# Row maxima of causal scores: the mask moves from TensorE products into VectorE's row maximum, and a sign check changes its source

**Trace summary.** The page is one execution under the profiler, slowest core; times in us unless marked ns, Lnnn a source line. Parts: engine busy times, 40 slices in busy tenths (PEclk is TensorE's granted clock), DMA queues, the critical chain, the costliest instruction groups (busy, mean ns, idle before and its releaser), DMA issues.

```text
span 2139.6 us, 25304 instructions
## 1 busy us (share of the span) xinstructions
PE 1926.9 (90%) x9818; PEld 1357.8 (63%) x9818; DVE 1314.8 (61%) x1403; ACT 891.5 (42%) x1191; POOL 478.7 (22%) x362
## 2 busy tenths in 40 slices
PE   4789888999999962799899999999999999989997
PEld 0344446666666642577677776777776777666776
DVE  5476767666466559577567468467478467577100
ACT  4646654577577660351361530261430261432000
POOL 0013442778667800000000011100011100011110
PEclk8889998799899986899999999999999999999999
DMA  7547357999999723456558558667568667658676
GB/s 263 163 111 219 118 156 170 307 315 292 324 272 317 244 83 144 172 212 257 206 210 318 190 172 254 208 250 293 189 174 248 212 246 278 239 163 231 159 174 134
DMA packets 156283, 464.72 MB, mean 217 GB/s; under 512 B 34176, under 2 KB 34816, under 8 KB 138752
## 3 DMA queue, kind: packets, MB, share of 16 engines
q1 hardware_dynamic: 123568, 324.16, 47.8%
q0 software_dynamic: 30432, 128.46, 19.4%
q10 hardware_dynamic: 2160, 10.43, 1.4%
HBM read 323.79 MB, written 139.20 MB: 216 GB/s over the span
## 4 chain that ended last, share of the span: by engine, by line
PE 42%; DMA 7%; DVE 7%; ACT 4%; issue 2%; SPq 0%; POOLq 0%; POOL 0%; DVEq 0%; ACTq 0%
PE ps L1946 15%; PE ps L1756 8%; PE ps L1758 7%; PE ps L1757 7%; DMA sign_h<-sign_h_scratch 5%; DMA up<-up_s_scratch 2%; PE ps L1815 1%; PE ps L1824 1%; ACT L1975 1%; DVE Y L2272 1%; PE ps L1865 1%; PE ps L1853 1%; PE ps L1776 1%; DVE hidden L2221 0%; DVE hidden L2218 0%
## 5 line engine op out<-in xcount | busy, mean ns | idle before, releaser
L1946 PE MATMUL ps<-XH,sign_h 128*128 128x512 f32 x768 | 309.2, 403 | 18.3 <-DMA sign_h<-sign_h_scratch 13.3
L1946 PE MATMUL ps<-XL,sign_h 128*128 128x512 f32 x768 | 302.3, 394 | 0.0
L1296 DVE TENSOR_REDUCE maxes<-ps 128x1 f32<-128x512 f32 (+3 forms) x384 | 191.3, 551 | 108.7 <-PE ps L1088 69.8
L1200 ACT ACTIVATE probs<-ps 128x512 f32<-128x512 f32 (+3 forms) x384 | 178.4, 490 | 116.7 <-PE ps L1115 91.0
L1756 PE MATMUL ps<-ZH,up 128*128 128x512 f32 x512 | 204.5, 399 | 15.6 <-DVE ZL L2301 8.9
L1758 PE MATMUL ps<-ZH,up 128*128 128x512 f32 x512 | 200.5, 392 | 0.0
L1757 PE MATMUL ps<-ZL,up 128*128 128x512 f32 x512 | 200.4, 391 | 0.0
L1946 PEld LDWEIGHTS ps<-XH,sign_h 128*128 128x128 f32 x768 | 146.0, 190 | 66.7 <-DMA sign_h<-sign_h_scratch 17.5
L1946 PEld LDWEIGHTS ps<-XL,sign_h 128*128 128x128 f32 x768 | 146.1, 190 | 31.6 <-issue 1.9
L1669 POOL DMA_DIRECT2D out<-product_scaled x64 | 55.9, 873 | 446.1 <-DVE product_scaled L2370 446.1
L1130 PE MATMUL ps<-probs,values 128*32 128x512 f32 (+3 forms) x768 | 136.2, 496 | 0.0
(11 more groups left out here) (366 smaller groups left out, 4203.5 us busy)
## 6 DMA issues: line engine op xcount, KB each, us to landing
sign_h<-sign_h_scratch SPq DMA_DIRECT2D x256, 256.0 KB, 4.2
up<-up_s_scratch SPq DMA_DIRECT2D x58, 1024.0 KB, 6.2
proj<-proj_s_scratch SPq DMA_DIRECT2D x58, 640.0 KB, 3.9
X<-in_x_read POOLq DMA_DIRECT2D x16, 1024.0 KB, 9.0
xn_scratch<-X SPq DMA_DIRECT2D x16, 1024.0 KB, 14.6
sign_raw<-in_sign SPq DMA_DIRECT2D x32, 512.0 KB, 8.5
sign_h_scratch<-sign_high SPq DMA_DIRECT2D x32, 512.0 KB, 7.3
up_s_scratch<-weight_split SPq DMA_DIRECT2D x16, 1024.0 KB, 5.8
```

What stands on the lines that cost most here:

```text
L1200: eng.activation(PT[p % NPT][:, e, 0:w], ps[:, score_bank(v, p, e), 0:w], ACT.Exp, scale=HD ** -0.5).then_inc(ex.sem, ex.unit)
L1296: eng.tensor_reduce(MAXES[:, e, q, k0 // T:k0 // T + 1], ps[:, ring_bank(n, ("max", m)), 0:w], AX.X, ALU.max).then_inc(mx_read.sem, mx_rea ...
L1946: mm = eng.matmul(ps[:, sign_bank(m)], s[q][:, f], x[:, n], start=n + w == 0, stop=n == NF - 1 and w == len(operands) - 1, skip_group_chec ...
```

**Starting point.**

- time, median of 3 runs: 2141.85 us (2139.91 to 2142.38)
- span of the profiled execution: 2139.6 us
- TensorE matmul busy: 1926.9 us, 90%
- VectorE busy: 1314.8 us, 61%
- ScalarE busy: 891.5 us, 42%
- GpSimd busy: 478.7 us, 22%

**Reference program.**

```python
scores = jnp.einsum('bqhd,bkhd->bhqk', q, k) / np.sqrt(HD)
mask = jnp.tril(jnp.ones((l, l), dtype=bool))
scores = jnp.where(mask, scores, jnp.float32(-1e+30))
p = jax.nn.softmax(scores, axis=-1)
o = jnp.einsum('bhqk,bkhd->bqhd', p, v)
...
x = x + tanh(g_xattn) * layer(layernorm(x))
x = x + tanh(g_ffn) * einsum('bsi,io->bso', layernorm(x), sign) * softplus(scale)
```

**Patch.** The mask products of the maxima go (those of the scores stay). VectorE handles a piece that touches the diagonal with one instruction that adds a wide mask (zeros, then the causal block) and takes the row maximum; it also writes the masked scores to SBUF. The signs are no longer split by GpSimd: the raw tile is stored for the block phase, and ScalarE sums the lower 16 bits of the raw values, in the same turn in which they arrive. The next load of a sign tile waits for that sum and for the store. In the block phase the low parts, and now the high ones too, are made only by the program of the set flag, and SyncE's program is in two versions as well.

```diff
-        SIGN_H, SIGN_L = ([sb(f"sign_{k}{a}", [P, HF, P], F32R) for a in range(2)] for k in ("high", "low"))
+        WIDE_MASK, MASKED = sb("wide_mask", [P, T]), [sb(f"masked_scores{a}", [P, T]) for a in range(3)]
...
+                def load_sign(e, n):
+                    past(eng, judged, n - 1, e + 1)
+                    past(eng, sign_out[e], n - 1)
                     eng.dma_start(SIGN[e][:], io["sign"][n:n + 1, :, e * HF:(e + 1) * HF].rearrange("a p f o -> (a p) f o")
                                   ).then_inc(sign_in[e].sem, sign_in[e].unit)
...
                 def store_weights(e, n):
-                    eng.wait_ge(probed.sem, probed.at(n, 2 * e + 2))
+                    eng.wait_ge(sign_in[e].sem, sign_in[e].at(n))
...
-                def probe(n, e):
-                    eng.wait_ge(sign_in[e].sem, sign_in[e].at(n))
-                    past(eng, sign_out[e], n - 1)
-                    eng.tensor_tensor(SIGN_H[e][:], SIGN[e][:], ONE[:].unsqueeze(2).to_broadcast([P, HF, P]), ALU.mult).then_inc(probed.sem, probed.unit)
-                    eng.wait_ge(probed.sem, probed.at(n, 2 * e + 1))
-                    past(eng, judged, n - 1, e + 1)
-                    eng.tensor_tensor(SIGN_L[e][:], SIGN[e][:], SIGN_H[e][:].bitcast(F32), ALU.subtract).then_inc(probed.sem, probed.unit)
...
                     for e in range(2):
-                        probe(n, e)
                         cut_weights(n, e)
...
-                    diag = k0 + w == (q + 1) * P
-                    mm = eng.matmul(ps[:, bank, 0:w], ST[0][n % 3][0:STACK, e, q * P:(q + 1) * P], ST[1][n % 3][0:STACK, e, k0:k0 + w],
-                                    start=True, stop=not diag, skip_group_check=True)
-                    if diag:
-                        mm = eng.matmul(ps[:, bank, w - P:w], t["ident_r"][:], t["masks_r"][:, 1], start=False, stop=True,
-                                        skip_group_check=True)
-                    mm.then_inc(mx.sem, mx.unit)
+                    eng.matmul(ps[:, bank, 0:w], ST[0][n % 3][0:STACK, e, q * P:(q + 1) * P], ST[1][n % 3][0:STACK, e, k0:k0 + w],
+                               start=True, stop=True, skip_group_check=True).then_inc(mx.sem, mx.unit)
...
-                    eng.activation(SIZE[:], SIGN_L[e][:].rearrange("p f o -> p (f o)").bitcast(F32), ACT.Abs,
+                    eng.activation(SIZE[:], SIGN[e][:].rearrange("p f o -> p (f o)").bitcast(I16)[:, 0::2], ACT.Abs,
...
-                        if front(n - 1) and p in JUDGE_AT:
-                            judge(n - 1, JUDGE_AT.index(p))
+                        if front(n) and p in JUDGE_AT:
+                            judge(n, JUDGE_AT.index(p))
...
-                    eng.tensor_reduce(MAXES[:, e, q, k0 // T:k0 // T + 1], ps[:, ring_bank(n, ("max", m)), 0:w], AX.X, ALU.max).then_inc(mx_read.sem, mx_read.unit)
+                    top, scores = MAXES[:, e, q, k0 // T:k0 // T + 1], ps[:, ring_bank(n, ("max", m)), 0:w]
+                    if k0 + w == (q + 1) * P:
+                        past(eng, mx_read, n, m - 2)
+                        eng.tensor_tensor_reduce(MASKED[m % 3][:, 0:w], scores, WIDE_MASK[:, T - w:T], 1.0, -3e38, ALU.add, ALU.max, top
+                                                 ).then_inc(mx_read.sem, mx_read.unit)
+                    else:
+                        eng.tensor_reduce(top, scores, AX.X, ALU.max).then_inc(mx_read.sem, mx_read.unit)
```

More of the change, by code:

```diff
@@ L8 @@
 I32 = mybir.dt.int32
+I16 = mybir.dt.int16
 ALU = mybir.AluOpType
@@ L849, in attention_phase @@
         SIGN = [sb(f"sign_raw{a}", [P, HF, P]) for a in range(2)]
-        SIGN_H, SIGN_L = ([sb(f"sign_{k}{a}", [P, HF, P], F32R) for a in range(2)] for k in ("high", "low"))
-        SIZE = sb("sign_low_size", [P, HF * P])
+        WIDE_MASK, MASKED = sb("wide_mask", [P, T]), [sb(f"masked_scores{a}", [P, T]) for a in range(3)]
+        sb("apart_of_sign", [P, 4 * HF * P - 4 * T])
+        SIZE = sb("sign_tail_size", [P, HF * P])
         WRAW = [sb(f"weight_raw{a}", [P, WIDE[a]]) for a in range(2)]
@@ L899, in attention_phase @@
         wall_in, wall_out = ev("wall_in", unit=16), ev("wall_out", unit=16)
-        probed, judged = ev("probed", per=4), ev("judged", per=2)
+        judged = ev("judged", per=2)
         weight_cut, wall_expand_y_cut = ev("weight_cut", per=4), ev("wall_expand_y_cut", per=6)
@@ L970, in load_operands, with load_weights @@
                         eng.dma_start(dst, src).then_inc(loaded[n % 2].sem, loaded[n % 2].unit)
-                def load_weights(e, n):
+                def load_sign(e, n):
+                    past(eng, judged, n - 1, e + 1)
+                    past(eng, sign_out[e], n - 1)
                     eng.dma_start(SIGN[e][:], io["sign"][n:n + 1, :, e * HF:(e + 1) * HF].rearrange("a p f o -> (a p) f o")
                                   ).then_inc(sign_in[e].sem, sign_in[e].unit)
+                def load_weights(e, n):
                     eng.dma_start(WRAW[e][:], io[("mlp_up", "mlp_proj")[e]][n:n + 1].rearrange("a p n -> (a p) n")
@@ L978, in store_weights @@
                 def store_weights(e, n):
-                    eng.wait_ge(probed.sem, probed.at(n, 2 * e + 2))
-                    eng.dma_start(io["sign_h"][n:n + 1, :, e * HF:(e + 1) * HF].rearrange("a p f o -> (a p) f o"), SIGN_H[e][:].bitcast(F32)
+                    eng.wait_ge(sign_in[e].sem, sign_in[e].at(n))
+                    eng.dma_start(io["sign_s"][n:n + 1, :, e * HF:(e + 1) * HF].rearrange("a p f o -> (a p) f o"), SIGN[e][:]
                                   ).then_inc(sign_out[e].sem, sign_out[e].unit)
@@ L993, in _ @@
                     load_weights(e, 0)
+                    load_sign(e, 0)
                 for a in range(UNITS):
@@ L1015, in _ @@
                             load_weights(0, n + 1)
+                            load_sign(0, n + 1)
                     if front(n):
@@ L1023, in _ @@
                             load_weights(1, n + 1)
+                            load_sign(1, n + 1)
                 store_heads(PAIRS - 1)
@@ L1034, in _ @@
                 eng.memset(ones_sum[:], 1.0)
+                eng.memset(WIDE_MASK[:, 0:T - P], 0.0)
+                eng.tensor_copy(WIDE_MASK[:, T - P:T], t["masks_r"][:, 1].bitcast(F32))
                 eng.memset(MAXES[:], -3e38).then_inc(ones_in.sem, ones_in.unit)
                 eng.wait_ge(ones_in.sem, ones_in.at(k=2))
-                def probe(n, e):
-                    eng.wait_ge(sign_in[e].sem, sign_in[e].at(n))
-                    past(eng, sign_out[e], n - 1)
-                    eng.tensor_tensor(SIGN_H[e][:], SIGN[e][:], ONE[:].unsqueeze(2).to_broadcast([P, HF, P]), ALU.mult).then_inc(probed.sem, probed.unit)
-                    eng.wait_ge(probed.sem, probed.at(n, 2 * e + 1))
-                    past(eng, judged, n - 1, e + 1)
-                    eng.tensor_tensor(SIGN_L[e][:], SIGN[e][:], SIGN_H[e][:].bitcast(F32), ALU.subtract).then_inc(probed.sem, probed.unit)
                 def cut_weights(n, e):
@@ L1499, in block_phase @@
         l_raw = ev("sign_again_in", per=NQ * NF, unit=16)
-        l_in = ev("sign_l_made", per=NQ * NF)
+        l_in = ev("sign_h_l_made", per=2 * NQ * NF)
         part = ev("n_part", per=2)
@@ L1551, in load_sign, with program @@
                             eng.wait_ge(x2.sem, x2.at(u, 3))
[L1552 to L1561, removed]
+                        eng.dma_start(SH[q][:].bitcast(F32), io["sign_s"][m, :, q * FQ:(q + 1) * FQ]).then_inc(s_in[q].sem, s_in[q].unit)
+                def program(with_low):
+                    for v in range(NB):
+                        for m in range(0 if v == 1 else 2, NM):
+                            load_weights(v, m)
+                        if v:
+                            for m in range(0 if with_low else NF):
+                                load_sign(v - 1, m)
+                    for m in range(0 if with_low else NF):
+                        load_sign(LAST, m)
+                both_kinds(eng, program)
                 eng.wait_ge(w_in.sem, w_in.at(LAST - 1))
@@ L1659, in low @@
                             eng.wait_ge(l_raw.sem, l_raw.at(u, NQ * (m + 1)))
-                            eng.wait_ge(s_in[q].sem, s_in[q].at(u, m + 1))
+                            eng.tensor_tensor(SH[q][:], SRAW[q][:], t["one"][:].unsqueeze(2).to_broadcast([P, FQ, P]), ALU.mult).then_inc(l_in.sem, l_in.unit)
+                            eng.wait_ge(l_in.sem, l_in.at(u, 2 * (NQ * m + q) + 1))
                             eng.tensor_tensor(SL[q][:], SRAW[q][:], SH[q][:].bitcast(F32), ALU.subtract).then_inc(l_in.sem, l_in.unit)
@@ L1938, in signs @@
                             for q in range(NQ):
-                                eng.wait_ge(s_in[q].sem, s_in[q].at(u, m + 1))
                                 if with_low:
-                                    eng.wait_ge(l_in.sem, l_in.at(u, NQ * m + q + 1))
```

(5 more changed lines are left out.)

**Effect.** New time over old: 0.9943, so faster.

Over six runs of each, the median went from 2142.77 us (2139.91 to 2147.34) to 2133.91 us (2127.58 to 2137.26). The ratio is 0.9943, with a 95% interval of 0.9926 to 0.9959: faster by 0.57%.

The account below looks back on a forecast made before the run. VectorE was taken to bound the dense run of maxima, despite a busy TensorE. Mask gain and instruction price, about 8 us each, cancel; about 1 us and 4 us for the stall remain: 2137 us, range 2117 to 2154.

Parts of the forecast that it names:

- the first term: Attention phase, mask products leaving TensorE: about 8 us gained where VectorE has slack, about 8 us lost in the dense run.
- VectorE sets the pace in the dense run of maxima, so a shorter TensorE gains little there: Start of each attention turn: VectorE takes ten maxima in 5.32 us without a gap; 10 of 16 masks there gain little.
- 0.06 to 0.11 each as forecast: TensorE time per mask product removed in the attention phase; 15 to 28 us in all, if nothing else bound.
- the masks outside that run gain 0.5 us a turn: Attention turns, where VectorE has slack: the other 6 masks save 0.08 us each over 16 turns, about 8 us gained.
- the combined instruction costs 0.06 us more each, 8 us in all, which cancels the gain: Dense run on VectorE: delivering the maximum adds 0.06 us to each of eight instructions, 16 turns, about 8 us lost.
- The rival of that step, 0.15 us more each: Dense runs lose 19 us against 8 gained, time about 2151 us; no chance of its own, slower overall 0.33.
- GpSimd's and the queue's earlier work may remove the stall, about 4 us at less than even odds: Between 535 and 585 us: TensorE's 4 us idle and low clock, about 8 us more, may go; counted as 4 us.
- The end of the phase: Last attention turn: ScalarE's checks leave it, and GpSimd loses four operations a turn; about 1 us gained.

**Why the prediction was right on the total, and wrong on what makes it.**

The forecast was 2137 us, 0.2% faster, out of three terms: the masks come out at nothing, a stall near 550 us goes away with less than even odds, and the phase's end gains 1 us. Measured were 2133.91 us, 0.57% faster. Direction and range held; the first term was wrong, and a loss was not foreseen. That the total came out 3 us from the forecast is partly luck: with the masks moved and nothing else the kernel gained 8 us where nothing was forecast, and the unforeseen loss hid about as much.

**Main cause of the measured outcome.** Two gains of about equal size, and a loss that takes part of them back. With the masks moved to VectorE and the signs left as they were, the ratio was 0.9959; with the signs changed and the masks left on TensorE, 0.9961. Both together gave 0.9943, where the product of the two is 0.9920 (the intervals leave open how much of that difference is real). The first shortens most steady turns of the attention loop from 23.0 to 22.5 us, some to 22.8. The second leaves the turn at 23.0 and removes one stall: with it alone, two turns near 550 us take 46.0 us together in place of 57.7, at full clock. The loss is a new wait of ScalarE for arriving sign tiles: with two tiles for each half of the signs and the check one turn later, that wait was gone and the ratio was 0.9904.

**Step: VectorE sets the pace in the dense run of maxima, so a shorter TensorE gains little there. Right as a mechanism, wrong as nothing.** With the whole change, the waits of TensorE's weight loads for VectorE's maxima rose from 9.9 to 25.1 us over 15 turns, about 1.0 us a turn. With the 0.5 us by which the turn shrank, that makes some 1.5 us a turn for the products that went. Read from the starts, the sixteen of one turn of the kernel before held TensorE for 1.4 us, most of them 0.06 to 0.11 each as forecast. But the start of the dense run had been paced by TensorE: VectorE had idled 0.21 us before its run of ten. Twelve maxima and their gaps went from 6.22 us (700.03 to 706.25) to 5.98 (622.86 to 628.84). VectorE negates the maxima of each of the two heads of a turn, and the stretch that ends with the first negation, the one with the dense run, gained 0.34 us a turn where none was forecast.

**Step: the masks outside that run gain 0.5 us a turn. Too high.** The stretch between the two negations gained 0.14 us. The count of masks was unsteady too: the forecast put ten in the dense run for the gain and eight for the price. Eight of the sixteen belong to the twelve maxima before the first negation, three more follow directly behind them, and five are left outside.

**Step: the combined instruction costs 0.06 us more each, 8 us in all, which cancels the gain. This step failed.** With the mask left out of the maxima altogether the turn was 22.35 us against 22.49: sixteen combined instructions cost 0.14 us a turn together, 0.009 us each. Between pairs 2 and 7 it was 0.27 us a turn, 0.017 each, still far under 0.06. The instruction's duration is the reduction's (686 and 687 ns on 512 columns), and the 83 ns of the read of its maximum pass while the next instruction is already running: in the dense run the successor starts 0.62 us after a combined instruction and 0.60 us after a reduction. The Trainium skill's page "VectorE: DVE Perf Modes", section "The perf-mode tier table (the rule you actually need)", lists both a reduction and a two-input operation at the single rate when an operand is in PSUM; the two durations agree with that. The same page of the Trainium skill, section "Two Vector instructions with no wait between them", says that an operation that also writes out its accumulator is two instructions; the trace shows the second one 245 times, at 83 ns. To count it as time was the mistake. The rival of that step, 0.15 us more each, fell with it; its own terms add up to 2152 us and not 2151.

**Step: GpSimd's and the queue's earlier work may remove the stall, about 4 us at less than even odds. Right in kind, and the odds settled in halves.** With the signs changed and the masks left on TensorE it goes wholly (11.7 us with its low clock). That the earlier start of a large store on SyncE's queue is what removes it, 525.22 us in place of 531.22, was not tested by itself. In the whole change a stall is back in its place: ScalarE waits 5.67 us there for a sign tile and TensorE 4.16 us behind it, so that only 57.7 - 51.7 = 6.0 us are gained, most of them by a shorter spell of low clock (6 us at half of full speed behind the stall, where it had been 14).

**Not foreseen: a new wait of ScalarE.** The sign check moved into the turn in which its tile arrives, and everything behind it on ScalarE waits too. In the first turn that is 9.41 us on ScalarE and 7.8 us on TensorE. The stretch from the first product to the maxima of the third pair of heads became 58.5 - 53.7 = 4.7 us longer (before rounding). Two later turns, near 700 us, took 23.6 and 23.5 us behind shorter waits of the same kind. With two tiles for each half of the signs and the check one turn later, the whole attention phase took 404.7 us against 419.3, and the ratio to the kernel before was 0.9904 against 0.9943; the two intervals, 0.9881 to 0.9927 and 0.9926 to 0.9959, just touch.

**The end of the phase** gained 61.1 - 58.8 = 2.3 us, forecast 1. With the check moved back by one turn it took 61.0 us again.

**What a single pair of profiles hides.** The attention phase of the changed kernel's profile is 6.2 us shorter, and the two spans differ by 4.2. The read phase ended 4.3 us earlier, the block phase took 1355.6 us against 1349.3. In four other kernels, among them the one with the masks alone, whose block phase is that of before, it took 1353.8 to 1355.4: the profile of before had a short one. So two executions of the same block phase differ by about as much, and the change need not be the reason; the timed ratios carry the size. Why the read phase ended about 4 us earlier in three of the six profiles stays open.

**What to carry to other kernels.**

Price an instruction that delivers a second result from the starts of its successors, and not by adding up durations: an 83 ns read cost 0.009 us in most turns. When work leaves an engine that waits for a partner, look in the waits for what it loses to the partner: about 1.0 of 1.5 us a turn went so. And a check that is moved next to the arrival of its data belongs behind everything on its engine that others wait for, or a tile later: here one wait on a load stopped ScalarE, and TensorE behind it, for 7.8 us.

**What the runs showed of the hardware.**

A stall of TensorE can cost more than its length. In the kernel before 4.13 us of waiting for operands were followed by windows with a granted clock of 0.88 and 0.78, and two turns took 57.7 us instead of 46.0: 11.7 us lost. With the whole change, 4.16 us of waiting at about the same place were followed by 0.86 and then 1.00, and 51.7 - 45.0 = 6.7 us were lost. Equal stalls, unequal bills: the clock stood at 0.50 of full speed (1.2 of 2.4 GHz) from 556 to 570 us in the kernel before, with TensorE busy all the time, and only from 546 to 552 us in the changed one. What made the first spell longer stays open. ScalarE's sum over 1024 int16 values taken with a stride of two (1055 ns) costs the same as over 1024 dense float32 values (1053 ns).
